# A new order of the steps on all five engines of an adaLN block kernel

### Which function is being tuned?

```python
# x: (4, 512, 256); mod: six vectors of 256 for each of the 4 sequences
mod = (_silu(L0_c) @ L0_wmod).reshape(4, 6, 1, -1)
sa, ca, ga, sb, cb, gb = (mod[:, i] for i in range(6))
ga = (2 * (ga >= 0) - 1) * jnp.maximum(jnp.abs(ga), 0.25)
gb = (2 * (gb >= 0) - 1) * jnp.maximum(jnp.abs(gb), 0.25)
h = _layernorm(x) * (1 + ca) + sa
x = x + ga * retention(h)       # 4 heads, rope, causal decay, group norm, silu gate, Wo
h = _layernorm(x) * (1 + cb) + sb
hidden = silu(h @ W1.T) * (h @ W3.T)      # 1024 wide
x = x + gb * (fwht(hidden) @ W2.T)
```

### Which lines change?

Only the table ORDERS is changed. Every engine has the same steps as before, in another order, over the whole program; instructions, semaphores, buffers and the order of the loads ahead of the lists stay. The beginning of each list, before (-) and after (+); the rest is laid out anew in the same manner:

```diff
     "SP": steps(
-        "0:rows 1:qb 2:qb 3:qb 4:qb 5:qb 0:out 1:out 6:qb 7:qb 2:out 3:out 4:out 5:out 6:out 7:out"),
+        "0:rows 1:qb 2:qb 3:qb 4:qb 5:qb 6:qb 7:qb 0:out 1:out 2:out 3:out 4:out 5:out 6:out 7:out"),
     "PE": steps(
-        "0:cols 0:ht 0:qk 0:vg 0:qkt 0:vg.1 0:rows 0:sc 1:ht 0:cols.1 0:st 0:o 1:qk 0:o.1 1:vg 0:had 0:st.1 "
-        "0:had.1 0:had.2 0:had.3 0:yt 0:had.4 0:had.5 0:proj 1:vg.1 1:qkt 1:st 0:had.6 0:had.7 0:h2t 2:ht 1:sc "
-        "0:up 1:o 1:o.1 2:vg 2:qk 0:up.1 2:vg.1 1:yt 0:down 2:qkt 1:proj 2:st 3:ht 0:up.2 0:up.3 1:h2t 3:qk "
...
+        "0:cols 0:ht 0:qk 0:vg 0:qkt 0:vg.1 0:cols.1 0:sc 0:st 0:rows 1:ht 0:o 0:o.1 0:st.1 1:vg 1:qk 1:vg.1 "
+        "0:had 0:had.1 0:had.2 0:had.3 0:yt 0:had.4 1:qkt 0:proj 2:ht 0:had.5 0:had.6 0:had.7 2:qk 0:h2t 1:st "
+        "2:vg 1:sc 2:qkt 0:up 2:st 1:o 1:o.1 2:vg.1 0:up.1 0:up.2 1:yt 0:down 3:ht 0:down.1 1:proj 2:st.1 0:up.3 "
...
     "DVE": steps(
-        "0:stats 0:norm 0:cols 0:wqk 0:hlo 1:stats 0:rope 1:norm 0:vlo 0:qklo 0:qb 0:vlo.1 0:rows 0:sc 0:sc.1 "
-        "0:cols.1 0:plo 0:st 1:hlo 0:plo.1 0:o 0:w2r 0:w2r.1 0:ss 0:o.1 1:rope 0:ss.1 0:y 0:w13 0:wo 0:y.1 0:st.1 "
...
+        "0:stats 0:norm 0:cols 0:wqk 1:stats 0:hlo 0:rope 1:norm 0:vlo 0:wo 0:qklo 0:qb 0:cols.1 0:w2r 0:vlo.1 "
+        "0:sc 0:sc.1 0:st 0:plo 0:plo.1 0:w2r.1 1:hlo 0:o 0:o.1 2:stats 0:ss 0:ss.1 1:vlo 0:rows 0:y 1:rope 0:y.1 "
...
     "ACT": steps(
-        "0:wqk 0:h 0:wvg 0:vg 0:kspl 0:qkt 0:qb 0:vg.1 0:w13 0:w2r 1:h 0:sc 0:sc.1 0:wo 0:st 0:o 0:w2r.1 0:hadr "
-        "0:ss 0:o.1 0:ss.1 0:w13.1 0:w2 1:vg 0:yt 0:st.1 0:w2.1 0:w2.2 0:w13.2 1:kspl 1:qkt 1:vg.1 0:h2 2:h 1:st "
...
+        "0:wqk 0:h 0:wvg 0:vg 0:wo 0:qkt 0:qb 0:vg.1 0:kspl 0:w2r 0:w13 0:hadr 0:w13.1 0:w2r.1 0:sc 0:sc.1 0:st "
+        "1:h 0:o 0:o.1 0:w13.2 0:ss 0:ss.1 1:vg 1:vg.1 0:w2 0:w13.3 0:yt 0:st.1 1:kspl 1:qkt 2:h 0:w2.1 0:h2 2:vg "
...
     "POOL": steps(
-        "0:stats 0:wvg 1:stats 0:rope 0:w2r 0:w2r.1 0:kspl 0:st 0:ss 0:ss.1 0:st.1 2:stats 1:rope 1:kspl 0:proj "
-        "1:st 3:stats 1:ss 1:ss.1 0:hid 2:rope 2:kspl 0:hid.1 1:proj 2:st 0:hid.2 4:stats 3:rope 0:hid.3 2:ss "
...
+        "0:stats 0:wvg 1:stats 0:rope 0:w2r 0:w2r.1 0:kspl 0:st 0:ss 0:ss.1 2:stats 1:rope 1:kspl 0:st.1 0:proj "
+        "2:rope 2:kspl 1:st 3:stats 1:ss 1:ss.1 0:hid 0:hid.1 0:hid.2 1:proj 0:hid.3 4:stats 2:st 3:rope 3:kspl "
...
```

### Where does the old version spend its time?

The page is one execution under the profiler, slowest core; times in us unless marked ns, Lnnn a source line. Parts: engine busy times, 40 slices in busy tenths (PEclk is TensorE's granted clock), DMA queues, the critical chain, the costliest instruction groups (busy, mean ns, idle before and its releaser), DMA issues.

```text
span 274.3 us, 5156 instructions
## 1 busy us (share of the span) xinstructions
PE 262.1 (96%) x1970; PEld 249.2 (91%) x1970; DVE 171.8 (63%) x347; ACT 122.1 (45%) x249; POOL 137.6 (50%) x159
## 2 busy tenths in 40 slices
PE   8987999979999999999999999999999999999993
PEld 7955998779999989999999999999999999999993
DVE  3369576989977757766658465844656567762322
ACT  2435634465463433634346624533463355324320
POOL 2184153437424981595125881692259527631731
PEclk9997559999999999999999999999999999999999
DMA  5999400100010001000100004001000031000111
GB/s 162 368 389 337 153 0 1 22 20 2 0 36 6 0 4 38 2 0 4 38 0 2 0 2 115 4 0 30 11 4 0 0 90 65 2 0 2 38 39 41
DMA packets 11584, 13.91 MB, mean 51 GB/s; under 512 B 1188, under 2 KB 9892, under 8 KB 11304
## 3 DMA queue, kind: packets, MB, share of 16 engines
q1 hardware_dynamic: 11560, 13.58, 15.4%
HBM read 9.64 MB, written 2.11 MB: 43 GB/s over the span
## 4 chain that ended last, share of the span: by engine, by line
PE 79%; POOL 9%; DVE 6%; DMA 2%; issue 1%; ACT 1%; SPq 1%; DVEq 0%; ACTq 0%
PE pu L329 29%; PE pacc L329 13%; PE pa L329 7%; PE pheads L329 6%; PE pb L329 5%; PE pheads L434 3%; PE pheads L458 3%; PE pstate L356 2%; PE pheads L336 2%; POOL rso L850 2%; PE pheads L460 2%; POOL hid_lo L890 2%; PE pstate L329 2%; DVE qb L617 1%; DMA wmod_sb<-wmod 1%
## 5 line engine op out<-in xcount | busy, mean ns | idle before, releaser
L329 PE MATMUL pu<-h_hi,w_hi 128*128 128x256 f32 x256 | 73.5, 287 | 0.0
L329 PE MATMUL pu<-h_lo,w_hi 128*128 128x256 f32 x256 | 72.4, 283 | 0.0
L329 PE MATMUL pu<-h_hi,w_lo 128*128 128x256 f32 x256 | 72.4, 283 | 0.0
L890 POOL TENSOR_TENSOR hid_lo<-hid,hid_hi 128x512 fp32r<-128x512 f32 x31 | 42.2, 1363 | 37.2 <-ACT hid_hi L837 37.2
L329 PEld LDWEIGHTS pu<-h_hi,w_hi 128*128 128x128 f32 x256 | 49.0, 191 | 0.6
L329 PEld LDWEIGHTS pu<-h_lo,w_hi 128*128 128x128 f32 x256 | 49.0, 192 | 0.1
L329 PEld LDWEIGHTS pu<-h_hi,w_lo 128*128 128x128 f32 x256 | 49.0, 191 | 0.0
L329 PE MATMUL pacc<-w_hi,hid_hi 128*128 128x256 f32 x120 | 35.1, 293 | 0.1
L687 DVE TENSOR_TENSOR hid<-silu,pu 128x512 f32<-128x512 f32 x32 | 21.8, 681 | 21.0 <-PE pu L329 13.8
L329 PE MATMUL pacc<-w_hi,hid_lo 128*128 128x256 f32 x120 | 33.9, 283 | 0.0
L329 PE MATMUL pacc<-w_lo,hid_hi 128*128 128x256 f32 x120 | 33.9, 282 | 0.0
(11 more groups left out here) (137 smaller groups left out, 645.5 us busy)
## 6 DMA issues: line engine op xcount, KB each, us to landing
raw<-w SPq DMA_DIRECT2D x4, 512.0 KB, 9.9
qb<-qkt SPq DMA_DIRECT2D x28, 64.0 KB, 2.0
out<-xres SPq DMA_DIRECT2D x7, 256.0 KB, 2.4
xres<-x SPq DMA_DIRECT2D x1, 1536.0 KB, 13.6
raw_w<-w SPq DMA_DIRECT2D x1, 1024.0 KB, 7.8
wmod_sb<-wmod SPq DMA_DIRECT2D x1, 1024.0 KB, 9.6
gates<-gate_dram SPq DMA_DIRECT2D x1, 1024.0 KB
xres<-x SPq DMA_DIRECT2D x2, 256.0 KB, 4.2
```

Source lines behind the costliest of these rows:

```text
L329: mm = pe.matmul(ps, a, c, start=start and n == 0, stop=stop and n == len(ops) - 1, skip_group_check=True)
L890: pool.tensor_tensor(hid_lo[:, k % 2], hid32[:, k % 2], hid_hi[:, k % 2].bitcast(F32), ALU.subtract).then_inc(p_hid.sem, 1)
```

### What were the times without the change?

| what | value |
|---|---|
| median of 3 executions | 269.17 us (268.91 to 271.38) |
| span of the profiled execution | 274.3 us |
| TensorE matmuls | 262.1 us busy (96%), 1970 instructions |
| VectorE | 171.8 us busy (63%), 347 |
| ScalarE | 122.1 us busy (45%), 249 |
| GpSimd | 137.6 us busy (50%), 159 |
| mean granted TensorE clock | 0.967 |
| waits of TensorE, the two longest | 2.1 us for VectorE's copy qb, 1.8 us for the transfer of qb |

### What was expected?

TensorE was taken to bound the kernel, busy 262.1 of 274.3 us, with gains only ahead of 60 us. Terms 1.5 + 0.7 + 1.3 - 0.5 = 3.0 us off 269.2 us gave 266.2 us, range 261.5 to 270.5 us.

### Faster or slower?

Slower: a run takes 3.3% more time than it did.

| kernel | median, us | ratio to the kernel before, 95% interval |
|---|---|---|
| before | 269.04 | 1 |
| new order (the change) | 278.86 (278.11 to 279.16) | 1.0332, 1.0283 to 1.0381 |

The account below looks back on a forecast made before the run.

Parts of the forecast that it names:

- VectorE takes back about 0.5 us: VectorE, 7.08 us busy from 30 to 40 us and 8.98 us from 50 to 60 us, costs 0.5 us.
- The base: Gains read from a profiled execution of 274.3 us span, clock 0.72 and 0.50 from 20 to 40 us; subtracted from 269.2 us.
- The idle time shrinks from 2.05 to about 0.5 us: TensorE's hole between gate rows and first scores, filled with second modulation columns, 3.41 us of work: 1.5 us gained.
- The clock, one chance in three, 1.3 us: The filled hole ahead of the first scores keeps the clock up for part of the stretch; counted as 1.3 us.
- The earlier transfers of q, 0.7 us: Transposed copies of the second unit's queries load earlier, saving part of the chain's 2.06 us transfer: 0.7 us.
- Nothing can come out of that stretch: TensorE, 40.00 us busy of 40.00 from 120 to 160 us, loses no matmul, so no gain there.
- The slower side: Clock falls as before or earlier over four-column matmuls, plus 1 us waits in the middle: 272 us; over 1% slower, chance 0.13.

Follow-up runs that it names:

- second profile: The kernel before, unchanged, executed and profiled once more: 268.82 us measured, span 266.6 us, mean granted clock 0.981.

### Why was the prediction wrong?

The forecast was 266.2 us, faster; the kernel came out at 278.9 us, against 269.0 us, which by the ratio of the runs is 3.3% or 8.9 us slower. The main cause is a pair of new neighbours in the orders of VectorE and GpSimd, which in two places leave TensorE waiting for an instruction of VectorE that GpSimd holds up: with both places mended the kernel took 6.2 us less. The step of the forecast that failed most is the price of VectorE, put at 0.5 us.

**The cause, in two places.** At the start, the new order makes VectorE take the statistics of unit 1 ahead of the split of unit 0. It waits for unit 1's tokens, and its split then falls beside GpSimd's 2.34 us weight split and takes 2.42 instead of 0.69 us; TensorE waits 4.08 us and goes on at half clock. With those two steps put back the new order took 3.6 us less, and with the two exchanged in the kernel before it took 2.5 us more. Behind the start, GpSimd goes on with large operations right behind the root that the second norm needs. The sixteen instructions of that norm took 0.41 us each in the kernel before, and up to 1.39 us, 0.87 us on average, in the new order; TensorE waited for them four times, 3.9 us in all. With GpSimd made to wait until the norm is done they were back at 0.41 us, and the kernel took 4.4 us less; 2.7 us of that show in the trace at the norm, and in the profiled execution the stall at the start was missing too, by other timing of the first steps. On top of the mended start the same wait gave 2.6 us, and both together gave 6.2 of the 8.9 us. The other 2.7 us lie in short new waits of TensorE behind 60 us (a transfer of q, a first norm held up by GpSimd, a split), 2.4 us in the trace; that is read from the trace, and no run shows it.

**"VectorE takes back about 0.5 us".** This is the term that was mis-sized most, as it held what came to 6.2 us. VectorE was counted as busier by its share in two stretches, while its instructions themselves became longer, 172.5 to 183.4 us for the same 347, and TensorE waited for them. The profile of before showed how: two instructions of the first norm took 0.73 us at 6 us, and 1.68 us at 16.6 us, where GpSimd was at work beside them.

**The base.** The forecast sized its gains by the profiled execution of before, span 274.3 us, and took them off the median time of 269.2 us. That start was not the usual one: a second profile had a span of 266.6 us, no hole ahead of the first scores, and a clock of 0.84 and 0.88 from 20 to 40 us, where the first had 0.72 and 0.50. What the change was to win back, 1.5 us of idle time and part of a low clock, mostly wasn't there to be won. This accounts for a missing gain of up to 3 us, not for the loss.

**"The idle time shrinks from 2.05 to about 0.5 us", 1.5 us.** It grew to 2.62 us. The columns did move into the hole, but they had been priced at 3.41 us, at half clock, and took 1.84 us at nearly full clock, so they filled 1.6 us less. The hole's end was set by VectorE's four copies of q, which took 3.94 us beside GpSimd's work on the Hadamard weights, much as in the kernel before (3.88 and 3.61 us), but began later, from the late start and from the output weights' split, 1.43 us, that the new order puts ahead of them. With the start and the second norm mended the hole was 1.47 us. With the weight split moved behind the copies as well it was gone, and the time stayed the same, 272.8 against 272.7 us. In the profiled execution the work in it ran at half clock; whether that is the reason stays open.

**The clock, one chance in three, 1.3 us.** From 20 to 40 us it was 0.78 and then 0.88, higher than the 0.72 and 0.50 that the forecast was read from, but no higher than the 0.84 and 0.88 of the second profile. It fell earlier instead: from 11 to 17 us, around the wait of 4.08 us, it was 0.50, against 0.84 and then 1.00 in the second profile. Over the first 60 us it was 0.86, against 0.91.

**The earlier transfers of q, 0.7 us.** That term was of the right size: the wait of 1.8 us for unit 1's transfer was gone, and one of 0.8 us for a later unit had come, 1.0 us less in all.

**"Nothing can come out of that stretch".** True of gains, and read as if the stretch were safe. TensorE full from 120 to 160 us says that every step there came just in time or early, not by how much. The slower side was named with a clock that falls over the columns, a few waits of 1 us in the middle and 272 us. Those waits came, four of 0.35 to 1.65 us for the norm among them; the columns ran at a granted clock of 1.00 and 0.93, and the clock fell to 0.50 only behind them, in the hole, where it is 0.50 from 26 us on. What it lacked was the start, where the exchange of the two steps stood in the diff.

### What carries over to other kernels?

When only an order changes, look for each instruction that TensorE waits on, and ask which operation of GpSimd now runs beside it: with the same instructions, VectorE's sum of busy time before and after is a first sign, here 172.5 and 183.4 us. A step that waits for a load is better put behind the steps whose inputs are there; here the wrong order of two steps in the first 15 us cost 2.5 to 3.6 us. Before a gain is sized from a profile, hold its span against the median time; where it is longer, the loss that it shows may be that execution's own.

### What did the runs show of the hardware?

- The norm's instruction and the split of VectorE, which read only SBUF, when they started while a GpSimd operation on SBUF was running, ended within 0.6 us of its end: the norm's instruction on 256 columns took 0.41 us alone and up to 1.39 us, the split of 512 columns 0.69 us alone and 2.42 or 2.61 us, beside operations of 1.29 to 2.34 us. A split that started 0.49 us ahead of GpSimd's took 0.66 us. With two GpSimd operations in a row, a pair of VectorE instructions took 1.03 and 1.36 us, 2.57 us together instead of 0.73 us, each ending within 0.2 us of one of them. The statistics weren't touched: a pair of them took 0.75 us at 43.63 us in the second profile of before, beside a GpSimd split from 43.38 to 44.18 us. The Trainium skill, page "SBUF — State Buffer", section "Who interferes with whom", says that VectorE and GpSimd share a pair of ports, that a `tensor_scalar` in a two-port mode or an instruction with two SBUF inputs contends for it, and that whoever starts first holds it while the other "fully blocks"; the traces agree, with 2.42 us for the split that started 0.47 us behind GpSimd's. No row names the port or the mode.
- VectorE's multiplications that read PSUM weren't touched: a product of a gate and a PSUM bank took 0.69 us at 42.18 us in the second profile of before, beside a GpSimd addition of 1.30 us, and the 32 products of the feed-forward gate and a PSUM bank took 0.65 to 0.69 us in both orders.
- Matmuls can take twice as long under a recorded clock of 1.00: in the first profile of before sixteen small matmuls took 3.55 us, and 1.92 us in the second, and the record gives 1.00 from 5 to 8 us for both. So either a low clock isn't always in the record or something else slowed them; no run here decides it. In the new order with the output weights' split moved back, sixteen such matmuls took 3.41 us in a stretch with a recorded clock of 0.50 (1.2 GHz), and 1.84 us without that move.
